# A graph attention layer on one core: another order of loads and stores on the sync queue

### What is the reference?

```python
n = X.shape[0]                     # 6250 nodes, 100000 edges sorted by dst, 128 features, 4 heads
h_src = (X @ W_src.T).reshape(n, H, D)          # X = relu(layernorm(x))
h_dst = (X @ W_dst.T).reshape(n, H, D)
e = leaky_relu(e_src[src] + e_dst[dst])
a = edge_softmax(e, dst, n)
h_neigh = segment_sum(a[:, :, None] * h_src[src], dst, n)
h_edge = (X_edge @ W_edge.T).reshape(-1, H, D)
a2 = edge_softmax(leaky_relu(e_edge + e_dst[dst]), dst, n)
h_edge_agg = segment_sum(a2[:, :, None] * h_edge, dst, n)
return x + (h_dst + h_neigh + h_edge_agg).reshape(n, H * D)
```

### What does the change do?

On SP's queue, the second part of x is loaded ahead of the two first index blocks, the third part ahead of the three weights, and the rest behind them. Later, the four parts of `base` are stored first, and the four copies of the same rows to `out` follow in a loop of their own; before, each copy followed its base part.

```diff
             load_x(0)
+            load_x(1)
             for c in range(2):
                 if raw_tiles(c):
                     load_idx(c, c)
-            load_x(1)
+            load_x(2)
             for n, w in enumerate((w_src, w_dst, w_edge)):
                 sp.dma_start(w_in[:, n, :], w).then_inc(S["weights_in"], 16)
-            for k in range(2, len(x_parts)):
+            for k in range(3, len(x_parts)):
                 load_x(k)
...
             def store_base(some):
                 sp.wait_ge(S["base_added"], some[-1][-1] // QUAD + 1)
-                part = bass.ds(some[0][0], some[-1][-1] + 1 - some[0][0])
+                part = part_of(some)
                 sp.dma_start(base_tiles[:, part, :], xn[:, part, :]).then_inc(S["base_out"], 16)
+
+            def store_fill(some):
+                part = part_of(some)
                 sp.dma_start(out_tiles[:, part, :], xn[:, part, :]).then_inc(S["fill_out"], 16)
...
                     for some in fills[1:]:
                         store_base(some)
+                    for some in fills:
+                        store_fill(some)
                     return
```

More of the change, by code:

```diff
@@ L408, in _, with part_of @@
             sp.dma_start(out_tiles[:, node_tiles, :], zeros[:, 0:P]).then_inc(S["fill_out"], 16)
+            def part_of(some):
+                return bass.ds(some[0][0], some[-1][-1] + 1 - some[0][0])
             def store_base(some):
                 sp.wait_ge(S["base_added"], some[-1][-1] // QUAD + 1)
-                part = bass.ds(some[0][0], some[-1][-1] + 1 - some[0][0])
+                part = part_of(some)
                 sp.dma_start(base_tiles[:, part, :], xn[:, part, :]).then_inc(S["base_out"], 16)
+            def store_fill(some):
+                part = part_of(some)
                 sp.dma_start(out_tiles[:, part, :], xn[:, part, :]).then_inc(S["fill_out"], 16)
```

### What does the profiler show before the change?

The page is one execution under the profiler, slowest core; times in us unless marked ns, Lnnn a source line. Parts: engine busy times, 40 slices in busy tenths (PEclk is TensorE's granted clock), DMA queues, the critical chain, the costliest instruction groups (busy, mean ns, idle before and its releaser), DMA issues.

```text
span 1027.1 us, 21883 instructions
## 1 busy us (share of the span) xinstructions
PE 897.6 (87%) x5620; PEld 750.5 (73%) x5620; DVE 795.6 (77%) x2160; ACT 348.0 (34%) x794; POOL 754.6 (73%) x796
## 2 busy tenths in 40 slices
PE   5889899999999788979988898898888888889896
PEld 4787787877778677767777776777767677777684
DVE  8787788888888677677777776777778677777875
ACT  6932342333334233323332332333233223323230
POOL 6777777777777777777777777777777777777760
PEclk9999999999999999999999999999999999899999
DMA  9879454545545445444544454454445444544420
GB/s 259 233 195 320 132 171 115 168 120 142 146 122 165 116 116 153 133 113 121 164 117 116 131 157 115 116 156 131 115 120 167 116 113 136 153 113 119 117 65 16
DMA packets 116188, 143.72 MB, mean 140 GB/s; under 512 B 39872, under 2 KB 97088, under 8 KB 109888
## 3 DMA queue, kind: packets, MB, share of 16 engines
q1 hardware_dynamic: 90704, 88.99, 27.5%
q0 software_dynamic: 25024, 54.40, 21.6%
q10 hardware_dynamic: 432, 0.00, 0.0%
HBM read 126.86 MB, written 16.46 MB: 140 GB/s over the span
## 4 chain that ended last, share of the span: by engine, by line
POOL 56%; issue 21%; PE 10%; DVE 8%; DMA 2%; SPq 2%; POOLq 1%; ACT 0%; DVEq 0%; ACTq 0%
POOL rows L535 53%; PE proj_ps L632 3%; PE agg_ps L678 3%; POOL rows L507 2%; SPq L414 1%; DMA base<-xn 1%; DVE msg L1157 1%; PE turn_ps L620 1%; DVE msg L1154 1%; PE agg_ps L603 1%; DMA rows<-table,idx 1%; DVE wt_ps L1126 0%; DVE run_max L1127 0%; SPq L413 0%; DVE wt_ps L1057 0%
## 5 line engine op out<-in xcount | busy, mean ns | idle before, releaser
L535 POOL DMA_INDIRECT rows<-table,idx x758 | 725.9, 958 | 231.8 <-issue 229.2
L678 PE MATMUL agg_ps<-msg,hot_memory 128*128 128x264 f32 x1568 | 414.6, 405 | 0.9 <-DVE xn L1186 0.6
L678 PEld LDWEIGHTS agg_ps<-msg,hot_memory 128*128 128x128 f32 x1568 | 292.9, 199 | 44.7 <-DVE xn L1186 0.8
L632 PE MATMUL proj_ps<-w_edge_t,xe 128*128 128x132 f32 x1568 | 271.9, 310 | 0.2 <-ACT turned L822 0.2
L632 PEld LDWEIGHTS proj_ps<-w_edge_t,xe 128*128 128x128 f32 x1568 | 240.5, 191 | 12.9 <-ACT turned L822 0.5
L822 ACT ACTIVATE turned<-turn_ps 128x512 bf16<-128x512 f32 x196 | 116.9, 597 | 360.9 <-PE turn_ps L620 359.9
L833 ACT ACTIVATE he<-proj_ps 128x432 f32<-128x432 f32 (+1 forms) x294 | 138.9, 490 | 104.7 <-PE proj_ps L633 102.0
L633 PE MATMUL proj_ps<-window,turned 128*128 128x12 bf16 x784 | 134.1, 171 | 0.0
L620 PE MATMUL turn_ps<-ident,hot_memory 128*128 128x128 f32 x784 | 126.9, 286 | 0.0
L1002 DVE TENSOR_TENSOR hot_memory<-wt_ps,rel 128x1024 f32<-128x1024 f32 x98 | 118.9, 1215 | 0.1
L1157 DVE TENSOR_TENSOR msg<-he,wt_ps 128x1024 f32<-128x1024 f32 x98 | 118.8, 1212 | 0.0
(11 more groups left out here) (132 smaller groups left out, 852.1 us busy)
## 6 DMA issues: line engine op xcount, KB each, us to landing
xe<-edge SPq DMA_DIRECT2D x49, 1024.0 KB
rows<-table,idx POOLq DMA_INDIRECT x758
runs<-dst_runs SPq DMA_DIRECT2D x49, 192.0 KB
base_rows<-base SPq DMA_DIRECT2D x98, 64.0 KB
out<-result SPq DMA_DIRECT2D x98, 64.0 KB
table<-hot_memory SPq DMA_DIRECT2D x12, 272.0 KB
base<-xn SPq DMA_DIRECT2D x3, 1024.0 KB, 10.1
out<-xn SPq DMA_DIRECT2D x3, 1024.0 KB
```

Of the source, the lines that this page charges most:

```text
L535: g_.indirect_dma_start(out=rows[:, q, t, :], out_offset=None, in_=table[:, :], in_offset=bass.IndirectOffsetOnAxis(ap=idx[:, idx_home(c, ...
L632: pe.matmul(proj_ps[n % 2][:, o:o + ROW], xe[:, q, t, :], w_edge_t[:, :], start=True, stop=True)
L678: pe.matmul(agg_ps[s][:, 0:G * GC], hot[:, q, t, :], msg[:, t, :, :].rearrange("p g k -> p (g k)"), start=(t == s * HALF), stop=False)
```

### How long did it take before?

| what | value |
|---|---|
| median of 3 runs | 1031.4 us (1030.11 to 1031.65) |
| the profiled execution | 1028.89 us, span 1027.1 us |
| PE busy | 897.6 us (87%) |
| DVE busy | 795.6 us (77%) |
| POOL busy | 754.6 us (73%) |
| GpSimd's 758 gathers from the table (L535) | 725.9 us busy, 231.8 us idle before them, 229.2 of it "issue" |
| the chain that ended last | POOL 56%, issue 21%, PE 10%, DVE 8%, DMA 2%, SP's queue 2% |
| DMA | 143.72 MB, mean 140 GB/s over the span |

### Did it help?

New time over old: 1.0047, so close to no change.

The changed kernel takes 1035.2 us (median of 6 runs, 1034.65 to 1036.89) against 1030.39 us for the kernel before (6 runs, 1029.66 to 1031.65). The ratio is 1.0047, with a 95% interval of 1.0034 to 1.006, so it is slower by 4.8 us (3.5 to 6.2).

The account below looks back on a forecast made before the run. The prediction took GpSimd's gather stream as the bound, tight at chunk 5's first gather; 3.1 us for the copy plus 0.8 us for the loads made 3.9 us, giving 1035.3 us, range 1031.6 to 1037.6 us.

Parts of the forecast that it names:

- GpSimd's gathers are the bound: GpSimd's stream: 758 gathers from 41.15 to 996.84 us, 0.3 us apart; any hold-up moves the end by as much.
- The copy costs 3.1 us, by its size and the DMA's rate, all of it on the gathers: SP's queue: first output copy puts 1.05 MB / 340 GB/s = 3.1 us more ahead of read-backs, delaying chunk 5's first gather.
- The 340 GB/s: DMA rate claimed for the full stretch behind the last base part, used to size the copy and the loads.
- the gather at 111.84 us: GpSimd's one tight place, taken as chunk 5's first gather, needing chunk 2's messages that VectorE finishes at about 111.7 us.
- Read-backs don't pass the copies: SP's queue: base read-backs go behind all stores, so they wait for the copies even if base is stored earlier.
- the other way to end, unslowed at 1031.4 us: Rival on SP's queue: transfers move side by side, the 2.10 us wait goes; within 0.2% was given chance 0.2.
- The loads cost 0.8 us: At the start, index blocks go behind 256 KB more of x, delaying raw gathers, chunk 0's messages and base parts 0.8 us.
- The 1.02 us that the first gather from the table waited: GpSimd's start: 1.02 us to spare, so the table's gathers start about when they did.
- Earlier x gains little: At the start, loading x sooner gains little, because the table's gathers have 1.02 us to spare; no separate size given.
- no tight place: GpSimd's stream was said to have one tight place, chunk 5's first gather; chunk 4's first gather wasn't named.
- the 3.9 us: Sum of 3.1 us and 0.8 us, claimed on chunk 5's first gather and on the kernel's end.

### Why was the prediction right, and which of its terms were not?

The prediction gave 1035.3 us and 1035.2 were measured; as a difference it gave 3.9 us and 4.8 were measured. Two costs make up the slowdown, and the larger by the medians is the one it named: the first 1,024 KB copy of the base rows to the output no longer moves while the queue is idle, but ahead of the read-backs of base, and GpSimd's stream of gathers has no slack to take that up. The new store order alone costs 2.5 us (1.4 to 3.5). With only that first copy put back behind the first base part, 0.5 us (-0.5 to 1.5) are left, and VectorE's wait for the first base rows falls from 5.70 to 1.75 us. The second cost is that of the load order, 1.9 us alone (0.8 to 2.8): it starts the gathers later, and it leaves TensorE idle for long enough that its clock falls. The two intervals overlap, so their order is not shown.

**GpSimd's gathers are the bound.** Right. They follow each other at 0.3 us before and after, and the end moves by the late start and by the gaps torn into the stream.

**The copy costs 3.1 us, by its size and the DMA's rate, all of it on the gathers.** Right in kind and near in size, by two errors that cancel. With the store order alone the base rows reach VectorE 3.9 us later, not 3.1, but the gathers stop for only 3.02 us beyond the usual 0.30. The 340 GB/s were read from the stretch in which the copy moved before; behind the base parts the DMA moved 312 to 314 GB/s from 88 to 96 us with the store order alone, by which the copy takes 3.4 us, as an estimate, and what makes up the rest of the 3.9 is open. And the prediction took the gather at 111.84 us for the first of chunk 5, with nothing to spare. Counted out from the first at 41.15 us it is the last of chunk 4; chunk 5's first began at 113.10 us. GpSimd starts 0.77 us after VectorE's messages end when it really waits for them, so that gather, due at 111.74 + 0.77 = 112.51 us, had 0.59 us to spare. That its row named VectorE meant nothing: its idle time was the 0.30 us that every gather has. The line of chunk 5's first gather in the kernel before:

```profile
113.10 0.95 POOL L535 DMA_INDIRECT rows<-table,idx  x1 [0.30 <-issue]
```

**Read-backs don't pass the copies.** Right as far as it was tested: the other way to end, unslowed at 1031.4 us, didn't come. But the read-backs had no chance to pass, since with the store order alone SP issued them 4.07 us later, after 11.55 us in which it issued the four copies; from issue to use they took 5.30 us, against 5.51 before. The Trainium skill says in "DMA: Bandwidth & Descriptors", section "Queues, rings and completion order", that on each DMA engine the descriptors of a queue are taken up in order, though a later one may finish its write first. No run here shows that by itself, since the delay stands before the issue.

**The loads cost 0.8 us.** This term was mis-sized: the load order alone costs 1.9 us (0.8 to 2.8). Three things went wrong in it.

- The index blocks delayed the first raw gather by 1.27 us, not 0.8.
- The 1.02 us that the first gather from the table waited was read as slack. The gather moved from 41.15 to 42.48 us, and its row still shows 1.02 us. TensorE takes the first raw quad's transposes ahead of the last table quad's projection, so the end of the table hangs on the same raw gathers and moves with them.
- "Earlier x gains little" left out that it could cost. TensorE finished the table's quads 0.9 us sooner, then idled 3.85 us for the raw rows instead of 1.60, and its granted clock was 0.50 from 40 to 46 us. That held chunk 0 up by 1.5 to 2.2 us, and the first gather of chunk 4, where the prediction saw no tight place, stopped for 2.42 us and, in the change run again, for 0.89. With 20 transposes that nothing reads in that gap the clock stayed at 1.00, chunk 0 was through 1.5 to 1.8 us sooner than in the two traces of the change, chunk 4 didn't wait, and the whole change cost 2.6 us (1.7 to 3.6) instead of 4.8 (3.5 to 6.2) and, repeated, 5.2 (3.8 to 6.6), each against the kernel before in its own set of runs. The Trainium skill, in "TensorE: Matmul & The Clock Gate", section "What's actually happening", ties TensorE's clock to how busy it has been of late; the traces here agree, with 0.50 behind the idle 3.85 us and 1.00 where transposes filled most of them.

The way in which the copy costs was foreseen; the hit to 0.1 us is luck, twice over. Copies at 2.5 us and loads at 1.9 make 4.4 us where 3.1 and 0.8 made 3.9, two errors of opposite sign. And the 3.9 us were added to 1031.4 us, the median of the first three runs, while all six have 1030.39: a base that is 1.0 us too high made up for a difference that is 0.9 us too small.

The split of the loads between late index blocks and lower clock isn't settled to better than about 1 us. Putting the index blocks ahead again brought 1.3 us back, keeping the clock up brought some 2.2 to 2.6. The two don't add up, since a later start shortens the wait at chunk 5: with the clock kept up, late start and gap took 3.27 us together in the trace, where the new store order without the late start took 3.14. The whole change with only the first copy put back wasn't run; it would have shown what the loads cost without the stores' wait.

### What carries over to other kernels?

A transfer that nobody waits for still belongs where its queue is idle: putting it last, behind work that is waited for, can put it ahead of the next load that is. Count an engine's instructions out before naming the one that a buffer gates, and test a wait for slack by asking whether what ends it hangs on the same source. Feeding one engine sooner while its next input comes no sooner only makes it idle longer, and on TensorE that can cost clock, as the 20 transposes in the gap showed here.

### What did the runs show of the hardware?

- TensorE's granted clock fell to 0.50 in or right behind idle stretches of 3.85, 3.60, 3.35 and 2.70 us in this stage (the change, the load order alone, the change again, the index blocks ahead again), and stayed at 1.00 behind 1.60 us in the kernel before and 1.74 and 1.91 us in the two runs with the loads as before. The low level lasted between 6 and 7 us each time.
- The stall for base rows costs clock too: after the change the granted clock was 0.53 from 114 to 120 us, against 1.00 before. TensorE had done nothing from 110 to 114 us.
- GpSimd, when it really waited for VectorE, started its gather 0.77 us after the end of the messages (95.53 to 96.30 and 118.59 to 119.36 us).
- Issuing a 1,024 KB store held SP for 0.37 to 0.40 us at 67.70 and 76.19 us and for up to 5.64 us at 76.61 us in the kernel before, so what SP issues behind a row of large stores starts late by itself.
